# A convolution, attention and expert network on one core: fewer dummy products, another order before the experts, and the last output in two halves

## The edit

- Behind the projections of the convolution, 3 dummy products run and not 5.
- On TensorE, the variances of both images (normalisations 3 and 4) come before both spreads, the projections of the other half move around them, and the dummy product ahead of the expert stage is gone.
- For image 1, the rounded x2 is written by a multiplication straight from the spread, ahead of the plain xn.
- The two products of the second up that need only the rounded x2 run ahead of the first up's product with the low part.
- The last visit is weighted in two halves of 256 columns. GpSimd adds image 2 and VectorE image 3, and each image has an output transfer of its own.

```diff
-            for p in range(NHALF):
-                sp.wait_ge(acc_done, E * (p + 1))
-                sp.dma_start(out[:, cols(p)], t2[:, cols(p)]).then_inc(out_sent, 16)
-            sp.wait_ge(out_sent, 16 * NHALF)
+            sp.wait_ge(acc_done, E)
+            sp.dma_start(out[:, cols(0)], t2[:, cols(0)]).then_inc(out_sent, 16)
+            sp.wait_ge(last_acc, 1)
+            sp.dma_start(out[:, image(2)], t2[:, image(2)]).then_inc(out_sent, 16)
+            sp.wait_ge(acc_done, E * NHALF)
+            sp.dma_start(out[:, image(3)], t2[:, image(3)]).then_inc(out_sent, 16)
+            sp.wait_ge(out_sent, 16 * 3)
...
             accumulate(VISITS - 2, 0, 1)
+            pool.wait_ge(acc_done, VISITS - 1)
+            pool.wait_ge(part_ready, VISITS)
+            nc.gpsimd.tensor_tensor(t2[:, image(2)], t2[:, image(2)], part[:, 1, 0:TOK], ALU.add).then_inc(last_acc, 1)
...
+            def high_x2_from_norm(n):
+
+                c = NORM_COLS[n]
+                dve.wait_ge(dev_ready, n + 1)
+                dve.wait_ge(spread_done, n + 1)
+                nc.vector.tensor_tensor(x2h[:, c], dev[:, c], PS[:, VAR_BANK[n], 0:c.stop - c.start],
+                                        ALU.mult).then_inc(x2h_ready, 1)
+
             def low_x2(n):
                 c = NORM_COLS[n]
                 dve.wait_ge(x2h_ready, n - 2)
+                dve.wait_ge(xn_ready, n)
...
             norm_variance(3)
             norm_variance(4)
-            for n in range(3, 5):
-                norm_out(n)
-                high_x2(n)
+            norm_out(3)
+            high_x2(3)
+            high_x2_from_norm(4)
+            norm_out(4)
...
-            weigh(VISITS - 1)
-            dve.wait_ge(part_ready, VISITS)
+            dve.wait_ge(down_done, MT * VISITS)
+            dve.wait_ge(combB_in[E - 1], 16 * NHALF)
+            dve.wait_ge(acc_done, VISITS - 2)
+            for i in range(2):
+                c = slice(i * TOK, (i + 1) * TOK)
+                nc.vector.scalar_tensor_tensor(part[:, 1, c], PS[:, Y_BANK[1], c], b2_sb[:, E - 1:E],
+                                               combB[:, E - 1, c], ALU.add, ALU.mult).then_inc(part_ready, 1)
+            dve.wait_ge(part_ready, VISITS + 1)
             dve.wait_ge(acc_done, VISITS - 1)
-            nc.vector.tensor_tensor(t2[:, cols(1)], t2[:, cols(1)], part[:, (VISITS - 1) % 2, :], ALU.add).then_inc(acc_done, 1)
+            nc.vector.tensor_tensor(t2[:, image(3)], t2[:, image(3)], part[:, 1, TOK:HALF], ALU.add).then_inc(acc_done, 1)
...
-            def up(n):
+            def up_high(n):
...
                 mm(o, w1h[e][:, ms], x2h[:, cols(p)], start=True, stop=False)
                 mm(o, w1l[e][:, ms], x2h[:, cols(p)], start=False, stop=False)
+
+            def up_low(n):
+
+                e, p, m = n // MT % E, n // (MT * E), n % MT
                 if n % (MT * E) == 0:
                     pe.wait_ge(x2l_ready, p + 2)
-                mm(o, w1h[e][:, ms], x2l[:, cols(p)], start=False, stop=True).then_inc(up_done, 1)
+                mm(PS[:, U_BANK[n % 2], :], w1h[e][:, m * 128:(m + 1) * 128], x2l[:, cols(p)],
+                   start=False, stop=True).then_inc(up_done, 1)
...
-            turn(5)
+            turn(3)
             conv_bias(0)
             energy(0)
...
             norm_center(4)
             norm_var(3)
+            norm_var(4)
             project_half(0, 1)
-            norm_var(4)
             norm_spread(3)
+            norm_spread(4)
             project_half(1, 0)
-            norm_spread(4)
             project_half(1, 1)
-            warm(3, 1)
...
-                up(n)
+                if n != 1:
+                    up_high(n)
+                if n == 0:
+                    up_high(1)
+                up_low(n)
```

More of the change, by code:

```diff
@@ L188, in hybrid_program @@
         part_ready, acc_done, out_sent = sem("part_ready"), sem("acc_done"), sem("out_sent")
+        last_acc = sem("last_acc")
         block = ctx.enter_context(nc.Block())
@@ L193, in cols, with image @@
             return slice(p * HALF, (p + 1) * HALF)
+        def image(b):
+            return slice(b * TOK, (b + 1) * TOK)
         def by_columns(images):
```

## The computation

```
x = gamma * conv_attention(x) + x            # 1x1 projections q, k, v; softmax along rows of pixels
t = to_tokens(x)                             # [4, 256, 128]
t = t + attention(layernorm(t))              # 8 heads of 16, softmax over the queries
h = layernorm(t)
logits = h @ gate_w.T                        # 8 experts, the best two, softmax of their logits -> comb
for e in range(8):
    y = gelu(h @ w1[e].T + b1[e]) @ w2[e].T + b2[e]     # 128 -> 512 -> 128, every token
    out += comb[:, e:e+1] * y
t = t + out
```

## The kernel as it stood

| What | Value |
|---|---|
| median of three runs | 182.87 us (182.51 to 183.68) |
| the profiled execution's own time | 183.82 us |
| its span | 181.9 us |
| TensorE (PE) busy | 173.6 us, 95% |
| VectorE (DVE) busy | 116.3 us, 64% |
| ScalarE (ACT) busy | 123.2 us, 68% |
| GpSimd (POOL) busy | 76.8 us, 42% |
| chain that ended last, by engine | PE 74%, DVE 8%, issue 7%, ACT 4%, POOL 3%, DMA 2% |
| mean granted TensorE clock | 0.999 of full speed |

### Profiler output for the unedited kernel

One profiled execution on the slowest core, in us unless ns is written; L12 is line 12 of the kernel. 1 busy time (PEld: TensorE's weight loads), 2 busy tenths in 40 slices (PEclk: granted clock), 3 DMA queues, 4 the chain that ended last, 5 costly groups with the idle time before them and its releaser, 6 DMA issues.

```text
span 181.9 us, 3337 instructions
## 1 busy us (share of the span) xinstructions
PE 173.6 (95%) x1277; PEld 119.1 (66%) x1277; DVE 116.3 (64%) x201; ACT 123.2 (68%) x185; POOL 76.8 (42%) x66
## 2 busy tenths in 40 slices
PE   6999999989998999999999999999999999999991
PEld 3357868766566545446665667578887878787870
DVE  1559544895685366446094958596888677666673
ACT  3516944318817743546996789687878999999970
POOL 8404218997203059405545175334052062333312
PEclk9999999999999999999999999999999999999999
DMA  4799200000000000670000000000000970000001
GB/s 136 271 374 421 121 0 0 4 0 4 0 5 0 2 0 4 197 263 5 0 0 4 0 2 0 4 0 0 0 7 7 253 263 0 0 4 0 0 0 58
DMA packets 5791, 10.94 MB, mean 60 GB/s; under 512 B 1280, under 2 KB 1664, under 8 KB 5520
## 3 DMA queue, kind: packets, MB, share of 16 engines
q1 hardware_dynamic: 5360, 10.65, 16.9%
q10 hardware_dynamic: 416, 0.08, 0.3%
HBM read 10.17 MB, written 0.56 MB: 59 GB/s over the span
## 4 chain that ended last, share of the span: by engine, by line
PE 74%; DVE 8%; issue 7%; ACT 4%; POOL 3%; DMA 2%; ACTq 0%; DVEq 0%; POOLq 0%
PE PS L1176 9%; PE PS L1180 8%; PE PS L1177 7%; PE PS L1196 6%; PE PS L1201 6%; PE PS L1204 6%; PE PS L1202 6%; PE PS L1044 3%; PE PS L1030 2%; POOL pairs L366 2%; PE PS L1106 2%; ACT room L525 2%; PE PS L1121 2%; DMA convw_sb<-convw 2%; PE PS L941 2%
## 5 line engine op out<-in xcount | busy, mean ns | idle before, releaser
L525 ACT ACTIVATE room<-PS,b_sb 128x512 f32<-128x512 f32 x64 | 43.6, 688 | 21.5 <-PE PS L1180 19.9
L787 DVE TENSOR_TENSOR Gl<-room,Gh 128x512 fp32r<-128x512 f32 x50 | 41.2, 832 | 13.6 <-ACT Gh L470 13.0
L374 POOL TENSOR_TENSOR x_sb<-x_sb,room 128x512 f32<-128x512 f32 x15 | 23.6, 1572 | 58.5 <-DVE room L796 58.5
L1176 PE MATMUL PS<-x2h,w1h 128*128 128x512 f32 x64 | 27.4, 429 | 0.6 <-DVE x2h L728 0.3
L470 ACT ACTIVATE Gh<-room 128x512 fp32r<-128x512 f32 x40 | 25.3, 632 | 1.3
L1180 PE MATMUL PS<-x2l,w1h 128*128 128x512 f32 x64 | 25.5, 399 | 0.0
L1177 PE MATMUL PS<-x2h,w1l 128*128 128x512 f32 x64 | 25.2, 393 | 0.0
L1201 PE MATMUL PS<-Gh,w2h 128*128 128x512 f32 x50 | 20.8, 416 | 0.0
L1202 PE MATMUL PS<-Gh,w2l 128*128 128x512 f32 x50 | 19.8, 395 | 0.0
L1204 PE MATMUL PS<-Gl,w2h 128*128 128x512 f32 x50 | 19.7, 395 | 0.0
L1176 PEld LDWEIGHTS PS<-x2h,w1h 128*128 128x128 f32 x64 | 12.0, 187 | 9.1 <-issue 4.9
(11 more groups left out here) (139 smaller groups left out, 291.8 us busy)
## 6 DMA issues: line engine op xcount, KB each, us to landing
room<-comb_rows SPq DMA_DIRECT2D x16, 256.0 KB, 5.7
w1raw<-w SPq DMA_DIRECT2D x8, 256.0 KB, 5.8
w_sb<-w SPq DMA_DIRECT2D x2, 1024.0 KB, 9.6
x_sb<-x SPq DMA_DIRECT2D x2, 256.0 KB, 3.3
dev<-xk SPq DMA_DIRECT2D x1, 512.0 KB, 6.5
out<-x_sb SPq DMA_DIRECT2D x2, 256.0 KB, 4.1
attw_sb<-attw SPq DMA_DIRECT2D x1, 320.0 KB, 7.0
cst<-consts SPq DMA_DIRECT2D x1, 228.5 KB, 6.6
```

What stands on the lines that cost most here:

```text
L374: nc.gpsimd.tensor_tensor(t2[:, cols(p)], t2[:, cols(p)], part[:, s, :], ALU.add).then_inc(acc_done, 1)
L525: nc.scalar.activation(G[:, n % GR, :], PS[:, U_BANK[n % 2], :], ACT.Gelu, bias=b1_sb[:, c:c + 1])\
L787: nc.vector.tensor_tensor(Gl[:, n % GR, :], G[:, n % GR, :], Gh[:, n % GR, :].bitcast(f32), ALU.subtract)\
L1176: mm(o, w1h[e][:, ms], x2h[:, cols(p)], start=True, stop=False)
```

## A guess before measuring

The prediction took the chain of waits, 74% of it TensorE's, to set the end. Savings of 0.5 us at the front, 0.25 and 0.45 before the experts and 0 at the end summed to 1.2 us: 181.6 us, range 180.7 to 182.6.

## On the chip

New time over old: 0.9965, so close to no change.

| | Before | Changed |
|---|---|---|
| median of 22 runs each | 183.31 us (182.51 to 184.02) | 182.61 us (182.02 to 183.44) |
| ratio, 95% interval | | 0.9965, 0.9952 to 0.9978 |
| span of the profiled execution | 181.9 us | 181.5 us |

The change makes the kernel 0.35% faster, 0.0035 x 183.31 = 0.64 us, with an interval of 0.40 to 0.88 us. That is about half of the 1.27 us between 182.87 and the forecast 181.6 us, and the 182.61 us lie just above the range. In the 22 runs the kernel before itself is 0.44 us above the three runs that the forecast started from. The profiled execution of the changed kernel is the slowest of its 22 runs (183.44 us).

A forecast was written before the change was run, and what follows sets the result against it.

The forecast's parts named there:

- two terms: Front, two dummy products fewer, 0.5 us saved; hand-over to the experts, 0.25 us and 0.45 us saved.
- a third, put at nothing: End of the kernel: weighting, sum and output in halves, counted as 0.
- The hand-over was forecast at 0.70 us: Before the experts: 0.25 us from rounding straight from the spread, 0.45 us from filling the wait for x2's low part.
- the filled wait: First up's wait for x2's low part, filled with second up's two high products at 0.23 us each; 0.45 us saved.
- the 0.25 us: Before the first up: rounding xn's second half straight from the spread skips a 0.29 us VectorE copy; 0.25 us given.
- low part of x2 would come no earlier: Hand-over: x2's low part still comes at about 58.8 us, because the plain xn is made later.
- The front was forecast at 0.5 us: Before the first energy product: two dummies fewer take 0.54 us off; the copies allow about 0.6; 0.5 us counted.
- nearly all of it was to count in every execution: Front: VectorE's last projection copy allows about 0.6 us, so nearly all of the dummies' 0.54 us counts.
- two engines would share the sum and a shorter transfer would pay for the second issue: End: GpSimd and VectorE add one half each; last issue at 179.6 to 179.9, half-length transfer makes up; 0 counted.
- The way in which it was to be slower: Fewer dummies let TensorE fall to half speed, first energy and apply taking twice as long; slower given 0.07.
- The 185.3 us: Time forecast if first energy (1.05 us) and apply (2.07 us) take twice as long at half TensorE speed.
- own sum of 1.2 us: Whole kernel: total saving from front 0.5, early rounding 0.25, filled wait 0.45 and end 0 us.

## Afterwards

### Why the prediction was half right

The direction and the places were right; two terms were too large, and a third, put at nothing, is a cost. The main cause of the gain is the hand-over to the experts: the first up product's wait for the low part of x2 is filled with the second up's high products, fed by an early rounded half. With this part alone changed the kernel had a ratio of 0.9979 (0.9965 to 0.9993) to the kernel before, 0.38 us; with everything changed except the interleaving it had 0.9999 (0.9982 to 1.0017).

**The hand-over was forecast at 0.70 us and is worth 0.60.** Counted from the first energy product to the first product of the attention heads inside the expert stage, it went from 53.65 to 53.05 us. The forecast added 0.25 us, for a first up that starts earlier because its rounded x2 is written straight from the spread, to 0.45 us for the filled wait. The filled wait is worth what was said: with the interleaving undone and the rest kept, the stretch was 53.51 us, 0.46 us longer. The step that failed is the 0.25 us. The forecast itself said that the low part of x2 would come no earlier, and a first up that still ends with the low part's product gains nothing from an earlier start: with the interleaving undone TensorE stood idle for the low part before the first up's last product. The 0.14 us that were left have another source, which the forecast left out. Counted from the first energy product, the low part came at 48.93 us before and at 48.81 us with the interleaving undone and at 48.80 with the rounded half copied late again. GpSimd's second power began 0.14 us earlier as well, 46.08 us behind the first energy product and not 46.22, and between the front and there only the second variance product has moved, ahead of a projection on TensorE; no run undid this order by itself, so that it is the source is argued. The early rounded half counts only through the interleaving: with it copied late and the interleaving kept, the stretch was 53.37 us, 0.32 us longer than in the changed kernel, because the low product then stood behind four high products.

**The front was forecast at 0.5 us and is worth about 0.45 where the dummies bind.** From the first dummy to the first energy product it was 2.21 and 2.22 us in two profiles with five dummies and 1.76 to 1.78 in three with three. In the chains, five dummies took 1.36 us and three took 0.89 us (with the interleaving undone), so each of the two counts 0.23 us; the forecast had taken two fifths of the five, 0.54 us. In a third profile with five the stretch was 2.36, in the changed kernel's own 1.87. The failed step is that nearly all of it was to count in every execution. TensorE's products took about twice as long in the first microseconds as later (the last two projections 1.91 us in the changed kernel's profile, 1.02 in that with the earliest rise of the clock), and the record of the full clock, 2.4 GHz, began anywhere from 4.59 to 8.26 us in the eight profiles. In the profile with the earliest rise, that of the change with a whole end, the bias products waited for their data, which landed at 7.23 us, and not for the dummies. The forecast took the one profile before for all runs.

**The end was forecast at nothing and costs about 0.17 us.** From the last weighting to the end, three kernels with a whole end took 3.86 to 3.95 us and four with GpSimd's half sum 4.05 to 4.12. The failed step is that two engines would share the sum and a shorter transfer would pay for the second issue. VectorE's half sum took 0.72 us beside GpSimd's and 0.42 us with GpSimd idle, so it was held: the two engines together ended the sum 0.04 us earlier than VectorE did alone. The Trainium skill's page "SBUF — State Buffer", section "SBUF: two separate sides", says of the port pair that VectorE and GpSimd share that the engine which comes second "fully blocks" for the other's instruction, also where VectorE's has two SBUF inputs and GpSimd's reads SBUF, as here. The trace agrees in kind: VectorE's sum began at 178.29 us and ended at 179.01, behind GpSimd's at 178.74. It does not agree in size: 0.27 us behind GpSimd's end is less than the 0.42 us that the sum takes alone. The weighting in two pieces takes 0.88 us and not 0.75, and two issues stand in a row. From the start of the weighting to the start of the last issue it is 179.15 - 177.38 = 1.77 us and not 1.51, and from there to the end 2.35 us and not 2.44: half the bytes gave back 0.09 of 0.26 us.

**The way in which it was to be slower did not come.** The dummies were thought to hold TensorE's speed. With three, the granted clock was at its full level, 2.4 GHz, from 8.26 us to the end of the span; the first energy products took 1.05 us and the apply 2.07 us, as before. The 185.3 us given for it do not follow from the forecast's own numbers either: 181.6 + 1.05 + 2.07 is 184.7 us.

**The sum.** By these stretches the change is worth 0.60 + 0.45 - 0.17 = 0.88 us where the dummies bind and 0.43 us where they do not; measured are 0.64 us (0.40 to 0.88). From the first product of the attention heads to the last weighting the eight profiles have 114.40 to 114.48 us, so what else differs between them stands ahead of the dummies. That the front does not give 0.45 us in every execution is also in the times: with the interleaving undone the stretches would leave 0.14 + 0.45 - 0.17 = 0.42 us, and measured are 0.02 us (-0.31 to 0.33); with the rounded half copied late they would leave 0.56 us, and measured are 0.09 us (-0.20 to 0.37). The recorded clocks point to the reason. The profile with the early rise has a mean granted clock of 0.997 (its record falls to half behind the last product, before the span ends), the others 0.999 or 1.000. In runs with 0.999 or more the mean span was 181.64 us for the kernel before, 181.28 with the interleaving undone and 181.24 with the late copy, 0.36 and 0.40 us less; in runs with 0.998 or less the differences were -0.02 and 0.21 us. These groups have 3 to 21 runs and were formed afterwards, so this is a sign and no proof, and how often the dummies bind stays open. The forecast's own sum of 1.2 us would give 181.67 and not 181.6 us, and its range was set from three runs of the kernel before with a median of 182.87 us, where 22 runs gave 183.31.

### What to carry to other kernels

Ask of an earlier input which input the consumer's end waits for last; an earlier first input is worth nothing by itself, but it is worth much when it lets later work of the same engine fill the wait for the last one. Before half of a short sum is given to a second engine, compare the operation's length beside that engine with its length alone: here 0.72 against 0.42 us left nothing to gain. Where the starts of two profiles scatter by more than the change is worth, count each stretch from its own first instruction. And a product taken out of a row is worth the difference between the longer and the shorter row (0.23 us here), not its share of the whole (0.27).

### What the runs showed of the hardware that was not expected

- The first energy product began anywhere from 8.46 to 9.93 us in eight profiles whose programs differ there by two dummies, 0.45 us. Part is the landing of the convolution weights (3.1 to 3.7 us behind their issue), but the larger part goes with TensorE's clock: the last two projections took 1.69 us in the changed kernel's chain, where the record of the full clock begins behind them (8.26 us), 1.42 us with five dummies put back, where it begins during them (6.85 us), and by the timelines 1.02 us against 1.91 in the profile where it begins before them (4.59 us). The page's line of the clock shows 9 in these slices all the same, because nothing is recorded there. What sets the moment of the rise was not tried.
- An output of 256 KB landed 2.0 us behind its issue. Of the two of 128 KB that follow each other in the changed kernel, the first landed after 1.8 us and the last after 2.0, so a transfer cut in two at the very end has little more than its earlier start to offer.
